# The last expert stage of a two-layer decoder: split weights against whole ones, and tokens by row against features by row

**Profiler page.** The page is one execution under the profiler, slowest core; times in us unless marked ns, Lnnn a source line. Parts: engine busy times, 40 slices in busy tenths (PEclk is TensorE's granted clock), DMA queues, the critical chain, the costliest instruction groups (busy, mean ns, idle before and its releaser), DMA issues. The chain is left out here.

```text
span 1304.4 us, 31319 instructions
## 1 busy us (share of the span) xinstructions
PE 1079.9 (83%) x11009; PEld 807.4 (62%) x11009; DVE 949.6 (73%) x2308; ACT 674.6 (52%) x1306; POOL 797.1 (61%) x895
## 2 busy tenths in 40 slices
PE   1799998888888887699978999994699888299992
PEld 0466665555555555566644666663598887299992
DVE  3598887479999996666644777775599976566764
ACT  2345554334455543345534655654789755166661
POOL 4788885535655651444436767762878687675662
PEclk9999999569999998699996999997799999599996
DMA  9930000000000000000000000000001001367765
GB/s 345 381 130 2 2 2 7 9 15 16 16 16 16 16 10 2 1 1 1 1 1 1 2 3 3 2 3 14 19 8 30 5 26 38 117 197 233 224 213 199
DMA packets 51705, 75.79 MB, mean 58 GB/s; under 512 B 13134, under 2 KB 31699, under 8 KB 51296
## 3 DMA queue, kind: packets, MB, share of 16 engines
q1 hardware_dynamic: 43488, 61.09, 14.7%
q0 software_dynamic: 4544, 8.47, 1.8%
q10 hardware_dynamic: 3520, 4.23, 0.9%
HBM read 40.89 MB, written 31.70 MB: 56 GB/s over the span
## 5 line engine op out<-in xcount | busy, mean ns | idle before, releaser
L630 DVE TENSOR_REDUCE maxes<-bank 128x8 f32<-128x1024 f32 x192 | 233.6, 1217 | 46.8 <-PE bank L422 45.5
L557 ACT ACTIVATE self_probs<-bank 128x1024 f32<-128x1024 f32 x128 | 129.1, 1022 | 45.7 <-PE bank L454 45.3
L788 POOL TENSOR_TENSOR self_k_hi_m<-self_kq_hi,const 128x512 fp32r<-128x512 f32 x64 | 66.5, 1038 | 73.4 <-ACT self_kq_hi L585 73.4
L1540 POOL DMA_INDIRECT returned<-relu_y,relu_slots x78 | 81.0, 1039 | 47.3 <-DVE relu_y L1512 32.8
L564 ACT ACTIVATE self_neg_max<-bank 128x512 fp32r<-128x512 f32 x64 | 38.2, 597 | 135.6 <-PE bank L467 135.6
L1458 ACT ACTIVATE relu_hidden<-bank,cols 128x256 f32<-128x256 f32 x156 | 74.1, 475 | 44.1 <-PE bank L1427 41.0
L1435 PE MATMUL bank<-relu_w_tiles,relu_hidden 128*128 128x128 f32 x624 | 95.0, 275 | 0.0
L1435 PEld LDWEIGHTS bank<-relu_w_tiles,relu_hidden 128*128 128x128 f32 x624 | 83.4, 192 | 0.0
L636 DVE TENSOR_SCALAR bank<-bank 128x1024 f32<-128x1024 f32 x64 | 78.2, 1224 | 3.3 <-PE bank L442 3.2
L2422 POOL DMA_INDIRECT routed<-latent_rows,latent_place_i x64 | 62.6, 978 | 24.4 <-issue 22.2
L454 PE MATMUL bank<-self_neg_max,const_r 32*128 32x512 f32 x256 | 63.7, 488 | 8.8 <-DVE bank L636 5.7
(11 more groups left out here) (409 smaller groups left out, 3523.4 us busy)
## 6 DMA issues: line engine op xcount, KB each, us to landing
relu_w_tiles<-in_w_ffn SPq DMA_DIRECT2D x39, 512.0 KB, 3.9
routed<-blank SPq DMA_DIRECT2D x1, 19760.0 KB, 61.4
relu_slots<-routed SPq DMA_DIRECT2D x39, 130.0 KB, 3.1
x_all<-in_x SPq DMA_DIRECT2D x8, 256.0 KB, 8.3
x_before<-x_all SPq DMA_DIRECT2D x8, 256.0 KB
relu_w_tiles<-returned SPq DMA_DIRECT2D x4, 512.0 KB, 8.0
latent_mask_rows<-returned ACTq DMA_DIRECT2D x4, 512.0 KB, 8.5
self_ctx_in<-in_ctx SPq DMA_DIRECT2D x8, 192.0 KB, 2.4
```

The costliest lines, as they stand in the source:

```text
L557: act.activation(probs[n % 2][:, 2 * pair:2 * pair + 2, :, :].rearrange("p u j q -> p (u j q)"), T[:, 2 * pair * GT:(2 * pair + 2) * GT], ...
L630: dve.tensor_reduce(out.rearrange("p j u -> p u j"), S.rearrange("p (u j k) -> p u j k", u=2, j=U), AX.X, ALU.max, negate=True).then_inc(m ...
L788: pool.tensor_tensor(out[n % 2][:, :, :], src[(n // GB) % 2][:, batch_cols(n)].bitcast(F32).unsqueeze(1).broadcast_to([P, U, P]), slots.un ...
L1540: pool.indirect_dma_start(returned[:, :], bass.IndirectOffsetOnAxis(ap=slots[t % NX][:, b, P:P + 1].bitcast(I32), axis=0), y[t % NY][:, b, ...
```

**Starting point.**

| what | value |
|---|---|
| time, median of 3 runs | 1313.2 us |
| lowest and highest run | 1306.53 and 1315.56 us |
| time of the profiled execution | 1306.53 us |
| its span | 1304.4 us |
| mean granted TensorE clock | 0.917 of full speed |
| transposes of the first expert tile start | 1139.76 us |
| TensorE busy in 1180 to 1220 us | 39.93 of 40 us |
| TensorE busy in 1220 to 1260 us | 40.00 of 40 us |
| GpSimd busy in 1220 to 1260 us | 24.41 of 40 us |

**Task.**

```python
def _L1_ffn_ref(x, router_w, router_b, w1, b1, w2, b2):
    H, F, E, TOPK = (128, 512, 8, 2)
    xf = x.reshape(-1, hid)
    logits = xf @ router_w + router_b
    probs = jax.nn.softmax(logits, axis=-1)
    topk_w, topk_i = jax.lax.top_k(probs, TOPK)
    topk_w = topk_w / jnp.sum(topk_w, axis=-1, keepdims=True)
    gates = jnp.zeros((T, E), dtype=x.dtype)
    gates = gates.at[jnp.arange(T)[:, None], topk_i].set(topk_w)
    h = jax.nn.relu(jnp.einsum('th,ehf->tef', xf, w1) + b1)
    y = jnp.einsum('tef,efh->teh', h, w2) + b2
    out = jnp.einsum('te,teh->th', gates, y)
    return out.reshape(bsz, seq, hid)
```

**Modification.** The rows and the first weights are no longer split: `up` is one plain f32 matmul of 256 columns. `down` takes the weights as the stationary operand and the hidden chunk as 256 moving columns, so its result has features on the partitions. ScalarE adds the second bias there (a column), TensorE turns the result back in two transposes, and VectorE multiplies by the gate. The two adds of VectorE, the split of weights and rows, and the 512 KB table of second biases go; one bank in PSUM takes the turned result. The weight tiles become four buffers, and the rows read back at the end get a buffer of their own.

```diff
-    HT, YT, TI = ps[0:2], ((ps[2], ps[5]), (ps[3], ps[6])), ps[4]
+    HT, YT, TI, TO = ps[0:2], ps[2:4], ps[4], ps[5]
...
-    w_tiles = buf("w_tiles", [P, NW * 2 * F1])
-    w_tile = [w_tiles[:, i * 2 * F1:(i + 1) * 2 * F1] for i in range(NW)]
-    bias2 = buf("bias2", [P, E1 * D])
+    w_tile = [buf(f"w_tile{i}", [P, 2 * F1]) for i in range(NW)]
     slots = [buf(f"slots{i}", [P, TB, ROW]) for i in range(NX)]
-    back = [w_tiles, spare[0]]
+    back = [buf("back0", [P, B * D]), spare[0]]
...
         def up(t, c):
             i = C1 * t + c
             if c == 0:
                 pe.wait_ge(s_done, t + 1)
-                pe.wait_ge(w_split, t + 1)
+                pe.wait_ge(w_in[t % NW], 16 * (t // NW + 1))
             if i - 1 > 0:
                 pe.wait_ge(hidden_done, i - 1)
-            of, out = slice(c * P, (c + 1) * P), HT[i % 2][:, 0:TT]
-            pe.matmul(out, w_hi[t % 2][:, of], s_hi[t % 2][:, :], start=True, stop=False)
-            pe.matmul(out, w_lo[t % 2][:, of], s_hi[t % 2][:, :], start=False, stop=False)
-            pe.matmul(out, w_hi[t % 2][:, of], s_lo[t % 2][:, :], start=False, stop=True).then_inc(hidden_made, 1)
+            pe.matmul(HT[i % 2][:, 0:TT], w_tile[t % NW][:, c * P:(c + 1) * P], s[t % 2][:, :], start=True, stop=True)\
+                .then_inc(hidden_made, 1)
 
         def down(t, c):
             i = C1 * t + c
             pe.wait_ge(hidden_done, i + 1)
             if c == 0 and t - 1 > 0:
-                pe.wait_ge(y_whole, TB * (t - 1))
+                pe.wait_ge(y_t_done, t - 1)
+            pe.matmul(YT[t % 2][:, 0:TT], w_tile[t % NW][:, F1 + c * P:F1 + (c + 1) * P], hidden[i % C1][:, :],
+                      start=c == 0, stop=c == C1 - 1).then_inc(y_summed, 1)
+
+        def transpose_out(t):
+            pe.wait_ge(y_t_done, t + 1)
+            if t > 0:
+                pe.wait_ge(y_done, t)
             for b in range(TB):
-                mm = pe.matmul(YT[t % 2][b][:, 0:P], hidden[i % C1][:, b * P:(b + 1) * P],
-                               w_tile[t % NW][:, F1 + c * P:F1 + (c + 1) * P], start=c == 0, stop=c == C1 - 1)
-            mm.then_inc(y_summed, 1)
+                mm = pe.transpose(TO[:, b * P:(b + 1) * P], y_t[t % 2][:, b * P:(b + 1) * P], sb["ident"][:, :])
+            mm.then_inc(y_back, 1)
...
-                if c == 0 and t + 1 < N_TILES:
+                if c == 1 and t + 1 < N_TILES:
                     transpose_in(t + 1)
+                if c == 2 and t > 0:
+                    transpose_out(t - 1)
...
+        def add_bias(t, r):
+            act.wait_ge(y_summed, C1 * (t + 1))
+            if t - 1 > 0:
+                act.wait_ge(y_back, t - 1)
+            act.activation(y_t[t % 2][:, :], YT[t % 2][:, 0:TT], ACT.Identity,
+                           bias=sb["cols"][:, bass.ds(r + (COL_RELU + C1), 1)]).then_inc(y_t_done, 1)
...
             for c in range(C1):
                 rectify(t, c, r)
-                if c == 0 and t + 1 < N_TILES:
-                    round_slots(t + 1)
+                if c == 1 and t > 0:
+                    add_bias(t - 1, r_before)
...
         def keep_slots(t):
-            dve.wait_ge(s_hi_done, t + 1)
+            dve.wait_ge(transposed, t + 1)
             if t >= 2:
                 dve.wait_ge(hidden_made, C1 * (t - 1))
-            dve.tensor_tensor(s_lo[t % 2][:, :], TI[:, 0:TT], s_hi[t % 2][:, :].bitcast(F32), ALU.subtract)\
-                .then_inc(s_done, 1)
+            dve.tensor_copy(s[t % 2][:, :], TI[:, 0:TT]).then_inc(s_done, 1)
...
         def weigh(t):
-            for b in range(TB):
-                dve.tensor_tensor(whole[t % 2][:, b, :], YT[t % 2][b][:, 0:P], bias2[:, bass.ds(e, D)], ALU.add)                    .then_inc(y_whole, 1)
-            dve.wait_ge(y_whole, TB * (t + 1))
+            dve.wait_ge(y_back, t + 1)
             if t >= NY:
                 dve.wait_ge(y_sent[t % NY], 16 * TB * (t // NY))
-            dve.tensor_tensor(y[t % NY][:, :, :], whole[t % 2],
+            dve.tensor_tensor(y[t % NY][:, :, :], TO[:, 0:TT].rearrange("p (b d) -> p b d", d=P),
                               slots[t % NX][:, :, P + 1].unsqueeze(2).broadcast_to([P, TB, P]), ALU.mult)\
                 .then_inc(y_done, 1)
```

More of the change, by code:

```diff
@@ L1359, in _, with relu_experts @@
             run(pool, slot)
-def relu_experts(nc, ctx, sem, sb, ps, w, b2, routed, returned, out, listed_early, listed, spare):
+def relu_experts(nc, ctx, sem, sb, ps, w, routed, returned, out, listed_early, listed, spare):
     X = sb["x"]
-    HT, YT, TI = ps[0:2], ((ps[2], ps[5]), (ps[3], ps[6])), ps[4]
+    HT, YT, TI, TO = ps[0:2], ps[2:4], ps[4], ps[5]
     tile_src, tile_w, tile_b = sb["tile_src"], sb["tile_w"], sb["tile_b"]
@@ L1371, in buf @@
         return ctx.enter_context(nc.sbuf_tensor(f"relu_{name}", shape, dt))
-    w_tiles = buf("w_tiles", [P, NW * 2 * F1])
-    w_tile = [w_tiles[:, i * 2 * F1:(i + 1) * 2 * F1] for i in range(NW)]
-    bias2 = buf("bias2", [P, E1 * D])
+    w_tile = [buf(f"w_tile{i}", [P, 2 * F1]) for i in range(NW)]
     slots = [buf(f"slots{i}", [P, TB, ROW]) for i in range(NX)]
-    back = [w_tiles, spare[0]]
-    s_hi, s_lo = ([buf(f"s_{part}{i}", [P, TT], F32R) for i in range(2)] for part in ("hi", "lo"))
-    w_hi, w_lo = ([buf(f"w_{part}{i}", [P, F1], F32R) for i in range(2)] for part in ("hi", "lo"))
+    back = [buf("back0", [P, B * D]), spare[0]]
+    s = [x[:, 0:TT] for x in spare[1]]
     hidden = [buf(f"hidden{i}", [P, TT]) for i in range(C1)]
-    whole = [x[:, 0:TB, :] for x in spare[2]]
+    y_t = [x[:, 0:TB, :].rearrange("p b d -> p (b d)") for x in spare[2]]
     y = [buf(f"y{i}", [P, TB, P]) for i in range(NY)]
@@ L1386, in relu_experts @@
     slots_in = [sem(f"slots_in{i}") for i in range(NX)]
-    s_done, s_hi_done, w_rounded, w_split = sem("s_done"), sem("s_hi_done"), sem("w_rounded"), sem("w_split")
+    s_done = sem("s_done")
     hidden_made, hidden_done = sem("hidden_made"), sem("hidden_done")
-    y_summed, y_whole, y_done, bias2_in = sem("y_summed"), sem("y_whole"), sem("y_done"), sem("bias2_in")
+    y_summed, y_t_done, y_back, y_done = sem("y_summed"), sem("y_t_done"), sem("y_back"), sem("y_done")
     y_sent = [sem(f"y_sent{i}") for i in range(NY)]
@@ L1446, in tensor @@
                     down(t - 1, c + 2)
-                if c == 0 and t + 1 < N_TILES:
+                if c == 1 and t + 1 < N_TILES:
                     transpose_in(t + 1)
+                if c == 2 and t > 0:
+                    transpose_out(t - 1)
         for c in range(2, C1):
             down(N_TILES - 1, c)
+        transpose_out(N_TILES - 1)
     def scalar(act):
@@ L1459, in rectify @@
                            bias=sb["cols"][:, bass.ds(r + (COL_RELU + c), 1)]).then_inc(hidden_done, 1)
[L1461 to L1467, removed]
+        def add_bias(t, r):
[4 more added lines that the diff above has]
+                           bias=sb["cols"][:, bass.ds(r + (COL_RELU + C1), 1)]).then_inc(y_t_done, 1)
         act.wait_ge(listed_early, 3)
+        r_before = None
         for t in range(N_TILES):
@@ L1474, in scalar @@
                 rectify(t, c, r)
-                if c == 0 and t + 1 < N_TILES:
-                    round_slots(t + 1)
+                if c == 1 and t > 0:
+                    add_bias(t - 1, r_before)
+            r_before = r
+        add_bias(N_TILES - 1, r_before)
         for i in range(NY):
@@ L1484, in keep_slots @@
         def keep_slots(t):
-            dve.wait_ge(s_hi_done, t + 1)
+            dve.wait_ge(transposed, t + 1)
             if t >= 2:
                 dve.wait_ge(hidden_made, C1 * (t - 1))
-            dve.tensor_tensor(s_lo[t % 2][:, :], TI[:, 0:TT], s_hi[t % 2][:, :].bitcast(F32), ALU.subtract)\
-                .then_inc(s_done, 1)
[L1491 to L1498, removed]
-        def weigh(t):
[L1501 to L1506, removed]
-            for b in range(TB):
-                dve.tensor_tensor(whole[t % 2][:, b, :], YT[t % 2][b][:, 0:P], bias2[:, bass.ds(e, D)], ALU.add)                    .then_inc(y_whole, 1)
-            dve.wait_ge(y_whole, TB * (t + 1))
+            dve.tensor_copy(s[t % 2][:, :], TI[:, 0:TT]).then_inc(s_done, 1)
+        def weigh(t):
+            dve.wait_ge(y_back, t + 1)
             if t >= NY:
                 dve.wait_ge(y_sent[t % NY], 16 * TB * (t // NY))
-            dve.tensor_tensor(y[t % NY][:, :, :], whole[t % 2],
+            dve.tensor_tensor(y[t % NY][:, :, :], TO[:, 0:TT].rearrange("p (b d) -> p b d", d=P),
                               slots[t % NX][:, :, P + 1].unsqueeze(2).broadcast_to([P, TB, P]), ALU.mult)\
                 .then_inc(y_done, 1)
-        dve.wait_ge(listed_early, 3)
-        dve.wait_ge(bias2_in, 16)
-        split_weights(0)
         keep_slots(0)
@@ L1522, in vector @@
                 keep_slots(t + 1)
-                split_weights(t + 1)
             if t > 0:
@@ L1560, in load_rows @@
                 .then_inc(slots_in[t % NX], 16)
```

(5 more changed lines are left out.)

**Outcome.** The edit cost 1.2% of the run time.

| what | before | after |
|---|---|---|
| time, median (lowest to highest), 8 runs each | 1309.9 us (1305.4 to 1317.19) | 1326.35 us (1322.04 to 1328.36) |
| span of the profiled execution | 1304.4 us | 1320.5 us |
| distance from one tile to the next at full clock | 3.42 us | 3.90 us |
| first `up` to the end of the last `down` | 137.4 us | 154.5 us |

The ratio after to before is 1.0125, 95% interval 1.0099 to 1.0151: the change makes the kernel 16.4 us slower (13.0 to 19.8, the ratio's bounds times 1309.9 us). The spans differ by 16.1 us.

A forecast was written before the change was run, and what follows sets the result against it. TensorE was taken to bound the expert stage: longer `up`, nearly equal `down` and 0.22 us for outgoing transposes make a tile 0.48 us longer, 18.7 us over 39 tiles, with start and end even. Predicted 1332 us, range 1323 to 1343.

The forecast's parts named there:

- in f32, one matmul of 256 columns costs `up` more than three fp32r ones: Expert stage, TensorE: a tile's `up` goes from 1.44 to about 1.74 us with plain f32 matmuls.
- `down` with 256 moving columns costs nearly what two of 128 did: Expert stage, TensorE: a tile's `down` stays near 1.75 us, as halving the matmuls doubles their columns.
- the turn back costs 0.22 us a tile: Expert stage, TensorE: the outgoing transposes add 0.22 us a tile, at the pace of the incoming ones.
- the work taken from VectorE is worth almost nothing: Expert stage, VectorE: dropping the split of weights and two adds gains almost nothing, as TensorE is busy 39.93 of 40 us.
- start and end of the stage are even: Expert stage's start and end: a shorter first preparation and one hop more behind the last tile, taken as even.
- 39 times the longer tile is the whole sum: Expert stage: a tile comes to about 3.9 us, 0.48 us more, and 39 tiles to 18.7 us.
- The forecast's rival: Expert stage: instructions cost their weight load, about 0.11 us; 39 tiles save 32 us, giving 1281 us; faster by over 1%: 0.04.

**Why the prediction was right, and where it missed.**

Main cause: TensorE was the full engine of the expert stage before and is after (39.93 and 40.00 us of 40 at a granted clock of 1.00), and the change gives it more to do per tile, 3.90 us where it was 3.42: 0.31 us of it for `up` in f32, and for the rest two more transposes (0.22 us) less some 0.05 us that `down` gives back. Over 39 tiles that is 18.5 us (39 x 0.475), of which 16.4 us (13.0 to 19.8) show in the kernel's time.

- Step: in f32, one matmul of 256 columns costs `up` more than three fp32r ones. Right. A chunk's `up` went from 0.36 to 0.43 us. With that part of the change alone the tile took 3.73 us and the kernel 10.0 us more than before. The forecast took the price from the recorded lengths of instructions of 512 columns, whose means (636 and 411 ns) take in a first stretch at a lower granted clock (0.79 from 550 to 570 us); the median of the f32 ones is 592 ns. It halved the difference to 0.11 us, and from start to start the f32 instruction of 256 columns takes 0.22 us against 0.12, so 0.10 us more. The Trainium skill, page "FP8 and Floating Point Precision", section "TensorE Precision Notes", says that true FP32 goes through the array in four passes. The trace agrees in size: 0.43 us against 0.12 us for an fp32r matmul of the same 256 columns is a ratio of 3.6. It can't be read more closely, as fp32r matmuls of 8 columns in this kernel also come 0.11 us apart. The kernel before splits the operands into high and low parts and makes one f32 product of three fp32r matmuls (0.36 us), which is less for TensorE than the plain f32 one, and the change gave that up.
- Step: `down` with 256 moving columns costs nearly what two of 128 did. Right, 0.43 against 0.44 us a chunk.
- Step: the turn back costs 0.22 us a tile. Right. With the two transposes left out of the full change, the tile fell from 3.89 to 3.67 us and the stage from 154.5 to 145.8 us.
- Step: the work taken from VectorE is worth almost nothing. Right, but not nothing. It fell from 28.31 to 8.91 us of 40 and TensorE's pace did not follow; with `up` alone in f32, VectorE at 13.88 us of 40, the kernel was slower too. In four tiles of the kernel before, though, TensorE stood 0.7 us in all until VectorE had split the next weights, and that came back.
- Step: start and end of the stage are even. Half missed. From the end of the last `down` to the end of the span it is 25.6 us in both. But from the first turn in to the first `up` it went from 1.59 to 1.18 us, since no high and low parts are made one after the other, and the stage's first turn in started 0.5 us earlier, which profile to profile moves by more. From the first `up` to the third turn in it went the other way, from 5.3 to 7.2 us.
- Step: 39 times the longer tile is the whole sum. This is the term that was too large, as not every tile of the kernel before kept the distance of 3.42 us. Between its third turn in and its last, 2.1 us of late tiles stood: 1.3 us ahead of turns in, where the rows from DRAM had not landed, and 0.7 us for VectorE's split of the weights. Of this 2.0 us came back. With the last turn back (0.2 us) lying behind the last `down`, 18.5 - 2.0 - 0.2 = 16.3 us, and the traces show 154.5 - 137.4 = 17.1 us from first `up` to last `down`. The other 0.8 us lies almost all ahead of the third turn in, where the granted clock is 0.50 in both kernels up to 1145 us; that the longer work costs more there because of the clock fits, but no run shows it alone.
- The sum was 18.7 us against 16.4 measured (13.0 to 19.8). The forecast time lay 5.7 us above the measured median; 3.3 us of that is the kernel before itself, whose median was 1313.2 us in 3 runs and 1309.9 us in 8.
- The forecast's rival, that an instruction costs its weight load whatever its columns and the time falls to 1281 us, did not hold. `up` cut into halves, 8 more instructions in each tile over the same columns, made the stage only 2.0 us longer (156.5 against 154.5 us).
- A second rival, not in the forecast, that the new trip over ScalarE makes TensorE wait, holds only at the margin. In the full change TensorE's weight loads wait 0.7 us for it. With `down` turned round alone, where ScalarE is busier (28.13 us of 40), the tile was 3.68 us in place of the expected 3.61.

`up` in f32 alone (10.0 us) and `down` turned round alone (9.6 us) add to 19.6 us, against 16.4 for both together. Their intervals, some 5 us either way, allow that. From first `up` to last `down` it is 10.7 and 8.5 us, so 19.2, against 17.1. The tiles alone add up to more as well: 0.31 and 0.26 us against 0.475, so 0.10 us too much in each of 39 tiles, 3.7 us, which is put down to the wait for ScalarE with `down` turned round alone. Against it, each of the two takes away late tiles that can be taken away only once (2.1 us, and 1.6 us with `down` alone, where 0.5 us stays), 1.7 us more than the 2.0 us of the full change: 19.2 - 3.7 + 1.7 = 17.2 us.

**What to carry to other kernels.**

Before work is moved off an engine, ask which engine is full in that stage, and price the change in that engine's time from start to start, not in instruction counts or in lengths. Where TensorE is full, splitting f32 operands into fp32r parts and paying with an idle VectorE is worth it at 256 columns: 0.36 us for three fp32r matmuls against 0.43 us for one in f32, though a split that ends just ahead of its use makes TensorE wait now and then (0.7 us here). Choose the operand order in which the result already lies the right way; turning it back cost 0.22 us in every tile.

**What the runs showed of the hardware that was not expected.**

- At full granted clock, an f32 matmul of 256 columns cut into two of 128, each with its own weight load, takes 0.45 in place of 0.43 us. A weight load is recorded at 0.19 us, so nearly all of the added loads lies under running matmuls.
- Two transposes of 128 f32 columns take 0.22 us, so one takes 0.11 us, half of a plain f32 matmul of 128 columns (0.22 us). The Trainium skill, page "TensorE: Matmul & The Clock Gate", section "Terms", calls the transpose mode four times faster for FP32; at 128 columns this trace shows twice. That need not be the mode's own pace: in the kernel before, fp32r matmuls of only 8 columns, at a granted clock of 1.00, also start 0.11 us apart, and no run here has longer transposes.

```profile
601.36 0.25 PE L939 MATMUL bank<-ffn_w_hi,ffn_x_lo 128*128 128x8 f32 x1
601.47 0.25 PE L937 MATMUL bank<-ffn_w_hi,ffn_x_hi 128*128 128x8 f32 x1
```
